# Attention scores from six part pairs on 96 rows instead of eight on 128

### Which function is being tuned?

```python
B, S, D, H, HD = 8, 512, 256, 16, 16
q = (x @ Wq + bq).reshape(B, S, H, HD).transpose(0, 2, 1, 3)
k = (x @ Wk + bk).reshape(B, S, H, HD).transpose(0, 2, 1, 3)
v = (x @ Wv + bv).reshape(B, S, H, HD).transpose(0, 2, 1, 3)
scores = einsum('bhqd,bhkd->bhqk', q / sqrt(HD), k)
scores = scores + attention_bias                 # [B, H, S, S], 128 MiB
scores = where(src_mask, -inf, scores)
probs = softmax(scores, axis=-1)
ctx = einsum('bhqk,bhkd->bhqd', probs, v)
```

### What does the change do?

The old list had eight pairs of (q part, k part), all but that of the two lowest parts. The new tables have six, in this order: (0, 2), (0, 1), (0, 0), (1, 0), (2, 0), (1, 1). The pairs (1, 2) and (2, 1) are no longer computed. `Q_ROWS[a]` is the set of the six row blocks that hold part `a` of q, `K_ROWS[a]` that of k: q's blocks hold the parts 0, 0, 0, 1, 2, 1, and k's hold 2, 1, 0, 0, 0, 1. `NP3` goes from 8 to 6, and with it the rows that the score matmul contracts over, `KR`, from 128 to 96, the scratch tensor and the q and k buffers.

```diff
-TERMS = [(0, 0), (0, 1), (0, 2), (1, 0), (1, 1), (1, 2), (2, 0), (2, 1)]
-NP3 = len(TERMS)
+Q_ROWS, K_ROWS = (slice(0, 3), slice(3, 6, 2), slice(4, 5)), (slice(2, 5), slice(1, 6, 4), slice(0, 1))
+NP3 = 6
 KR = HD * NP3
...
                 else:
                     P.wait_ge(g_p2, 2 * b + n + 1)
-                g = slice(a, NP3, 3) if n else slice(3 * a, min(3 * a + 3, NP3))
+                g = (Q_ROWS, K_ROWS)[n][a]
                 k = len(range(NP3)[g])
                 load(d_p[b % 2][n], sc_qk[b, n, mt, g].rearrange("i p s -> p i s"), parts[b % 2][n][:, a:a + 1, mt, :].broadcast_to([128, k, S]))
```

### What did one profiled run look like?

How to read it: one execution, slowest core, us unless ns; L and a number is a source line. 1 busy time by engine, 2 the same in 40 slices (tenths; PEclk the granted TensorE clock), 3 DMA queues, 4 the chain that set the end, 5 groups by cost and what they waited for, 6 DMA issues and landing times.

```text
span 1008.3 us, 19654 instructions
## 1 busy us (share of the span) xinstructions
PE 984.2 (98%) x6746; PEld 735.4 (73%) x6746; DVE 840.8 (83%) x1984; ACT 749.6 (74%) x1234; POOL 690.6 (68%) x365
## 2 busy tenths in 40 slices
PE   8999999999899999999999999999999899999998
PEld 7879988999565565656656565656666699999898
DVE  6699999997968999999999999999999655555653
ACT  7754576546689999999999999999999544444444
POOL 2666766764257988989989899998988744444210
PEclk9999999999999999999999999999999999999999
DMA  8748778879999999999999999999999522221001
GB/s 276 273 132 295 259 253 302 311 249 332 368 300 406 387 390 377 384 390 360 392 367 362 370 354 395 374 352 365 348 354 272 140 86 67 75 75 42 22 22 42
DMA packets 141412, 275.26 MB, mean 273 GB/s; under 512 B 19954, under 2 KB 76018, under 8 KB 141186
## 3 DMA queue, kind: packets, MB, share of 16 engines
q1 hardware_dynamic: 140882, 273.93, 76.9%
q10 hardware_dynamic: 432, 0.07, 0.0%
HBM read 222.03 MB, written 51.92 MB: 272 GB/s over the span
## 4 chain that ended last, share of the span: by engine, by line
PE 85%; DVE 5%; ACT 4%; DMA 4%; issue 1%; SPq 1%; POOL 0%; DVEq 0%; ACTq 0%; POOLq 0%
PE psT L734 20%; PE psH L618 17%; PE psO L618 16%; PE psV L747 11%; PE psS L723 11%; PE psQ L618 4%; DMA t_ks<-sc_qk 3%; PE psS L721 2%; PE psA L618 2%; DVE t_y L1104 1%; ACT t_chf L1021 1%; ACT t_cTh L846 1%; SPq L280 1%; PE psX L771 1%; DMA t_wi_f<-in_L_cond_Wi 1%
## 5 line engine op out<-in xcount | busy, mean ns | idle before, releaser
L1507 POOL TENSOR_TENSOR t_bt<-t_bt,t_mb 128x1024 f32<-128x1024 f32 x198 | 418.7, 2149 | 49.7 <-DMA t_bt<-in_fside_Bx16xSxS 49.4
L1288 DVE CUSTOM_DVE_ANT_0 t_bt<-psS,t_bt 128x512 f32<-128x512 f32 x512 | 338.1, 686 | 30.5 <-PE psS L723 29.3
L956 ACT ACTIVATE t_bt<-t_bt,t_nm 128x512 f32<-128x512 f32 x512 | 346.0, 721 | 4.5 <-DVE t_nm L1288 4.5
L734 PE MATMUL psT<-t_idf,t_bt 128*128 128x128 f32 x2048 | 308.9, 273 | 1.1 <-ACT t_bt L956 0.9
L734 PEld LDWEIGHTS psT<-t_idf,t_bt 128*128 128x128 f32 x2048 | 249.8, 141 | 67.5 <-ACT t_bt L956 19.2
L723 PE MATMUL psS<-t_ks,t_qs 128*128 128x512 bf16 x512 | 195.1, 381 | 4.4 <-DMA t_ks<-sc_qk 4.2
L846 ACT ACTIVATE t_pt<-psT 128x512 f32<-128x512 f32 x268 | 159.6, 596 | 25.0 <-PE psT L734 24.4
L1298 DVE COPY t_pt<-psT 128x512 f32<-128x512 f32 x244 | 167.3, 686 | 2.6 <-PE psT L734 2.6
L747 PE MATMUL psV<-t_pt,t_vs 128*17 128x512 f32 x1024 | 134.2, 598 | 0.0
L723 PEld LDWEIGHTS psS<-t_ks,t_qs 128*128 128x128 bf16 x512 | 49.9, 98 | 91.3 <-DVE t_nm L1288 83.4
L883 ACT ACTIVATE psH<-psH,t_bi 128x512 f32<-128x512 f32 x64 | 42.4, 662 | 71.6 <-PE psH L618 68.4
(11 more groups left out here) (185 smaller groups left out, 1951.3 us busy)
## 6 DMA issues: line engine op xcount, KB each, us to landing
t_bt<-in_fside_Bx16xSxS SPq DMA_DIRECT2D x256, 512.0 KB, 7.3
sc_qk<-t_parts SPq DMA_DIRECT2D x64, 384.0 KB, 6.6
t_qs<-sc_qk SPq DMA_DIRECT2D x64, 256.0 KB, 6.0
t_ks<-sc_qk SPq DMA_DIRECT2D x64, 256.0 KB, 7.1
t_wo_f<-in_L_cond_Wo SPq DMA_DIRECT2D x8, 1024.0 KB, 6.0
sc_qk<-t_parts SPq DMA_DIRECT2D x32, 256.0 KB, 8.0
t_wi_f<-in_L_cond_Wi SPq DMA_DIRECT2D x7, 1024.0 KB, 8.3
sc_v<-t_v SPq DMA_DIRECT2D x8, 544.0 KB, 8.4
```

What stands on the lines that cost most here:

```text
L734: ins = e.transpose(psT[turned_bank(n)][:, kk, :], bt[u % NB][:, t, kk * 128:(kk + 1) * 128], idf[:, :])
L956: e.activation(p, p, ACT.Exp, bias=nm[:, n % NR:n % NR + 1], scale=-1.0).then_inc(a_exp, 1)
L1288: e.tensor_tensor_reduce(bt[u % NB][:, t, :], s, bt[u % NB][:, t, :], -1.0, 3.0e38, ALU.add, ALU.min, nm[:, n % NR:n % NR + 1]).then_inc(v ...
L1507: e.tensor_tensor(bt[u % NB][:, hs, :], bt[u % NB][:, hs, :], mb[b % 2][:, hs, :], ALU.add).then_inc(g_M, 1)
```

### How fast was the old version?

| | us |
|---|---|
| Median of three runs | 1011.04 |
| The three runs | 1009.85, 1011.04, 1013.28 |
| Span of the profiled execution | 1008.3 |
| TensorE matmuls busy | 984.2 (98%) |
| TensorE weight loads busy | 735.4 (73%) |
| VectorE busy | 840.8 (83%) |
| ScalarE busy | 749.6 (74%) |
| GpSimd busy | 690.6 (68%) |

### Faster or slower?

New time over old: 1.0431, so slower.

| | before | after |
|---|---|---|
| Median | 1010.44 us | 1052.53 us |
| Ratio of after to before, 95% interval | | 1.0431 (1.0396 to 1.0466) |
| Span of the profiled execution | 1008.3 us | 1051.1 us |
| TensorE matmuls busy | 984.2 us | 994.9 us |
| Span less that | 24.1 us | 56.2 us |

The 42.8 us of span are 32.1 us more without a matmul and 10.7 us more of matmul time for the same work. The instructions of the four computing engines are the same in both kernels; 28 matmul records are missing from the trace after (6718 for 6746), so the time without a matmul is slightly overstated.

What follows compares the result with a forecast made beforehand. The prediction took TensorE to bound the kernel in attention, with the DMA queues full. From 1011 us it took 5 us (4 us shorter waits, 1 us earlier bias loads, 0 us compute) to give 1006 us, range 1000 to 1012 us.

Steps and rivals of the forecast that it cites:

- That TensorE is not affected by the 96 rows: Attention's score matmul: fewer rows leave its mean 381 ns and the weight load's 98 ns alone, so 0 us from compute.
- strongest way to the other side: Weight load or matmul on 96 rows loses overlap: 50 ns per 512 tiles, 26 us, 1032 us; slower by over 0.3%: 0.05.
- That a quarter less to transfer shortens the waits for the k loads and lets the bias loads land earlier, 5 us in all: Attention's full queues: smaller loads and stores save 4 us of waits, plus 1 us through bias loads landing earlier.
- That the waits for k loads fall by half, 4 us: TensorE's idle time before the score matmul, 7.8 us in 6 waits ended by k's load, loses about half, 4 us.
- That the smaller stores bring nothing in the first stage, since TensorE does not wait there: Half of the 16.8 MB saved goes in the first stage, where TensorE does not wait for it; no gain counted.

### Why was the prediction wrong?

**The main cause.** The change made the kernel slower because the q and k loads are of 96 rows and write 96 of the 128 partitions. In the kernel before, 96-row loads and a 96-row matmul, with all eight copies stored as before, gave 1056.45 us, ratio 1.0441, against 1.0431 for the change. The other way round, six copies stored as the change does (the sequences in reverse order in the scratch tensor), with the loads put back on 128 rows, gave 1011.71 us, ratio 1.003.

**Where the time goes.** From 450 to 750 us the 2 KB packets, four in five of them of q and k, rose from a mean of 93 to 118 ns, and the 4 KB packets of the bias from 172 to 192 ns. For each load of q or k there are two of the bias, 256 packets. So the engine time for one q or k load went from 128 x 93 to 96 x 118 ns, 0.6 us less, and for its two bias loads 256 x 20 ns, 5.1 us more. That is 4.5 us more over 16 engines, 0.28 us, and for 128 loads 36 us. This is an estimate, since the means are taken from one part of the stage; it is near the 42.8 us that the span grew. The queues had been full, so it came out as waiting: TensorE's matmuls stood still for a k load for 35.6 us, after 4.2 us before.

**That TensorE is not affected by the 96 rows: right.** The 96-row matmul alone ran in 1009.34 us, ratio 1.0004, with the weight load at a median of 97 ns and the matmul at 381. The forecast's strongest way to the other side, a lost overlap of the weight load, did not happen. The slower end came from the DMA, which the forecast had only as a source of gain.

**That a quarter less to transfer shortens the waits for the k loads and lets the bias loads land earlier, 5 us in all: the step that failed.** It took fewer bytes for less time in the queues. The bytes fell by 16.8 MB, as forecast, but the rate in a full stage fell more, from 370 to 329 GB/s between 450 and 600 us. The bias loads landed in 8.6 us for 7.3. The shape of a load counted for more than its size. Cutting each 128-row load of the kernel before into rows 0 to 95 and 96 to 127, with the same bytes and the same 2 KB packets, gave a ratio of 1.0715, and cutting it at row 64, 1.1002 (1110.67 us). In the second the median 2 KB packet was at 126 ns, for 84 ns uncut. So it is loads that do not span all 128 partitions that have the slow packets, whichever rows they leave to another one. How much of the time of these two runs comes from their doubled number of DMAs is not separated; in the change itself that number is the same as before.

In the traces a load of either shape raises its semaphore in 16 steps, which fits all 16 engines taking part; for a k load they are spread over 1.5 us before and 2.1 us after. What collides is not seen there. The Trainium skill, in "SBUF — State Buffer", section "Door 1: The DMA port swizzle", has the partitions spread over 16 ports, with 0 to 63 on the eight even ones and 64 to 127 on the eight odd ones, and says that bandwidth depends on how many ports a transfer reaches. By that, a load of rows 0 to 95 puts two thirds of its rows on half of the ports, and each half of a load cut at row 64 reaches eight ports. The runs agree in that the cut at 64 was slower than the cut at 96 (ratios 1.1002 and 1.0715). By the number of ports alone a load of rows 0 to 95 reaches all 16 and would lose nothing, and here it lost 4.4%; no run here counts ports. The Trainium skill, in "DMA: Bandwidth & Descriptors", section "The descriptor swizzle", has each engine write a port of its own in a load of 128 partitions; here the 2 KB packets took 84 ns in the median with such loads, the least of all shapes (from 450 to 750 us, 113, 122 and 127 ns with loads of 96 rows, cut at 96 and cut at 64).

**That the waits for k loads fall by half, 4 us: wrong in sign, and wrong in what was counted.** The 7.8 us in 6 waits were taken for idle time of the matmuls, but only 4.2 us in 3 waits were that; the other 3.6 us were idle time of the weight-load queue. So even by its own reasoning the term came to about 2 us. Measured, the waits of the matmuls grew by 31.4 us, to 35.6 us in 15 waits, and those of the two queues together by 45.5 us.

**The clock, which the forecast left out.** TensorE ran at the full 2.4 GHz (granted clock 1.00) throughout the attention stage before. After, it fell to 1.2 GHz six times in attention, for 3.4 or 6.8 us each. The first fall, at 340.9 us, came while the engine was idle, from 339.05 us on, for a k load that landed at 343.02 us, and all six began in such a stretch of 2.6 to 4.6 us without a matmul or 1.1 us after it. The matmuls took 10.7 us more in the whole span. With the loads back on 128 rows the clock of the profiled execution was 1.00, and with the 96-row matmul alone too, so this follows from the waits and is no cause beside them.

**That the smaller stores bring nothing in the first stage, since TensorE does not wait there: right, as far as the runs tell.** With six copies stored and 128-row loads the ratio was 1.003, at a share of the queues of 1.00. A quarter of the stores, 24 of 96, are issued after 253 us, in attention, where the forecast counted on them for a part of its gain; they brought none there either. A quarter of a per cent may even be lost by the new spacing of the scratch tensor: ten slots from block to block for eight, with nothing else changed but the 96-row matmul, gave 1.0025.

What stays open: how the 96 rows are dealt out to the engines, and so why one load slows another one's packets, was not measured directly. Nor do the runs separate the reading of these rows from HBM from their writing into the buffers. With all of q stored ahead of all of k, six copies took 1030.91 us and eight 1045.32 us; whether the fewer stores made this difference, or the about 12 MB between q and k in place of 16 MB, was not tested.

### What carries over to other kernels?

Where the DMA queues are full, try loads into SBUF on all 128 partitions first, even if a quarter of the rows is never used: here that was worth 4% (1052.53 and 1011.71 us) for 8 MB more to load. Do not price a smaller transfer by its bytes; compare the packet times and GB/s of the shape that it will have. An experiment that moves data to other addresses needs a run with that move alone, since it may cost as much as what is being tested.

### What did the runs show of the hardware?

- A load on part of the partitions slows the packets of full loads that run beside it: with 96-row loads of q and k, bias packets of 4 KB took a mean of 216 ns beside 2 KB packets and 173 ns away from them; with 128-row loads they took 173 and 171 ns.
- Cutting each 128-row load of q and k into two of 64 rows, with the same bytes, cost 10%; a part of it may be the doubled number of DMAs.
- Where the blocks lie in HBM counts. With all of q ahead of all of k (16 MB apart instead of 2 MB) and the eight copies kept, the kernel took 1045.32 us, ratio 1.035. The median 2 KB packet stayed at 84 ns, and the last part of a k load landed 7.6 us after the end of its issue for 6.5. With q beside k, the sequences in reverse order and six copies, the ratio was 1.003. What in the memory does this was not found.
- The weight load and the matmul took nearly the same time over 96 rows as over 128: 97 and 98 ns, 381 and 379 ns in the median.
